# Attention with experts: x resident on chip, and the first query tiles run inside the context stage

### What is the reference?

```python
q = _layernorm(x) @ Wq
k, v = jnp.split(context @ Wkv, 2, axis=-1)
q = layer_norm(q, ln_q_g, ln_q_b)
# split in 8 heads of 64; one null row is put ahead of k and of v
q = jax.nn.softmax(q, axis=-1) * SCALE
k = jax.nn.softmax(k, axis=2)
ctx = jnp.einsum('bhnd,bhne->bhde', k, v)
out = jnp.einsum('bhnd,bhde->bhne', q, ctx)
x = x + layer_norm(out, ln_out_g, ln_out_b) @ Wout
# then, on _layernorm(x): RMS norm, a router over 8 experts, softmax,
# each expert takes its 256 best of the 2048 rows (top_k), fc1, gelu, fc2,
# rows are weighted with the gates and scattered back: x = x + ffn(_layernorm(x))
```

### What was edited?

x and its transpose are loaded whole, in four loads of two batches each, during the context stage; the transpose lies where the experts' weights go later. The high halves of x are made by ScalarE and the low halves by GpSimd, one batch (two tiles) at a time; before, VectorE made both for one tile. The statistics of x stay on VectorE, in groups of three tiles and later of one; the bias is added in x itself by GpSimd in the same groups, so the second load of x for the residual goes away. All queries are split products; before, tiles 0 to 2 were whole. PSUM banks are dealt anew (queries in banks 4 and 5, output in 1 and 2), and the pipeline's steps 0, 1 and 2 run within the context stage after its steps 6, 7 and 8. The attend waits for the kv of its own batch. The mean of the output weights moves from the end of the context stage to its step 4.

```diff
-def steps(n, stages, extra={}):
+def steps(n, stages, extra={}, begin=0, end=None):
 
     lag = max(l for l, _ in stages)
-    for i in range(0, n + lag):
+    for i in range(begin, n + lag if end is None else end):
         for l, stage in stages:
             if 0 <= i - l < n:
                 stage(i - l, (i - l) % 2, (i - l) // 2)
...
-        xT_hi, xT_lo = (w.rearrange("q (p k) n -> q p k n", p=2) for w in
-                        (w2_hi[:, 0, 0:2 * KH, 0:P], w2_lo[:, 0, 0:2 * KH, 0:P]))
+        xT_hi, xT_lo = (w[:].rearrange("q a f h -> q (a f h)").rearrange("q (b k n) -> q b k n", b=NB, k=KH)
+                        for w in (w2_hi, w2_lo))
+
+        xT = [w[:].rearrange("q f n -> q (f n)").rearrange("q (b k n) -> q b k n", b=NB // 2, k=KH) for w in (w1, w2)]
...
-        xT = sba("xT", [P, 4, KH, P])
-        xs = sba("xs", [P, 4, H])
-        xr = sba("xr", [P, 2, H])
-        statx = sba("statx", [P, 2, 6])
+        xs = sba("xs", [P, NT, H])
+        statx = sba("statx", [P, NT, 6])
...
+        parts = [(t, t + 3) for t in range(0, 12, 3)] + [(t, t + 1) for t in range(12, NT)]
+
+        def part_of(t):
+            return t // 3 if t < 12 else t - 8
...
+            def x_load(g):
+
+                half, two = xT[g // 2], slice(2 * (g % 2), 2 * (g % 2) + 2)
+                sp.dma_start(half[:, two], a["xT"][2 * g:2 * g + 2].rearrange("b q k n -> q b k n")).then_inc(s_xT[g], 16)
+                sp.dma_start(xs[:, 4 * g:4 * g + 4, :],
+                             a["x"][2 * g:2 * g + 2].rearrange("b (s q) h -> q (b s) h", q=P)).then_inc(s_xs[g], 16)
...
-            for t in range(4):
-                x_load(t, t % 2, t // 2)
-            for dst, src in late:
-                sp.dma_start(dst, src).then_inc(s_late, 16)
+            x_load(0)
             for b in range(AHEAD + 2, NB):
                 ctx_load(b)
+                x_load(b - AHEAD - 1)
+                if b == AHEAD + 2:
+                    for dst, src in late:
+                        sp.dma_start(dst, src).then_inc(s_late, 16)
+            for dst, src in last:
+                sp.dma_start(dst, src).then_inc(s_last, 16)
+            sp.wait_ge(s_xl, NB)
             w_load(0)
...
-            steps(NB, [(0, keys), (1, k_turn), (0, values), (1, k_times_v)],
-                  {1: query_mean, 2: bias_row, NB: output_mean})
-
-            Q, O = bank[0:2], bank[2:4]
-            TQ, TO, W, X = bank[4:8]
+            Q, O = bank[4:6], bank[1:3]
+            TQ, TO, W, X = bank[6], bank[3], bank[0], bank[7]
...
-                if isinstance(t, int) and t < Q_WHOLE:
-                    x_loaded(pe, t, p, r)
-                    for k in range(KH):
-                        mm = pe.matmul(Q[p][:, :], x_of(xT, t, p)[:, k, :], wq[:, k, :], start=(k == 0),
-                                       stop=(k == KH - 1))
-                    mm.then_inc(s_q, 1)
-                    return
-                if isinstance(t, int) and t == Q_WHOLE:
+                if t == 0:
                     pe.wait_ge(s_wql, KH)
-                pe.wait_ge(s_xl, t - Q_WHOLE + 1)
+                pe.wait_ge(s_xl, r + 1)
+                col = slice(p * P, (p + 1) * P)
                 for k in range(KH):
-                    pe.matmul(Q[p][:, :], xT_hi[:, p, k, :], wq_lo[:, k, :], start=(k == 0), stop=False)
-                    pe.matmul(Q[p][:, :], xT_hi[:, p, k, :], wq_hi[:, k, :], start=False, stop=False)
-                    mm = pe.matmul(Q[p][:, :], xT_lo[:, p, k, :], wq_hi[:, k, :], start=False, stop=(k == KH - 1))
+                    pe.matmul(Q[p][:, :], xT_hi[:, r, k, col], wq_lo[:, k, :], start=(k == 0), stop=False)
+                    pe.matmul(Q[p][:, :], xT_hi[:, r, k, col], wq_hi[:, k, :], start=False, stop=False)
+                    mm = pe.matmul(Q[p][:, :], xT_lo[:, r, k, col], wq_hi[:, k, :], start=False, stop=(k == KH - 1))
...
-                if isinstance(t, int) and t < 2:
-                    pe.wait_ge(s_kv, NB)
+                pe.wait_ge(s_kv, r + 1)
...
+            tile_stages = [(4, o_turn), (0, queries), (7, xn_turn), (3, attend), (2, q_turn), (7, route), (4, project)]
+            steps(NB, [(0, keys), (1, k_turn), (0, values), (1, k_times_v)],
+                  {1: query_mean, 2: bias_row, 4: output_mean,
+                   6: lambda: steps(NT, tile_stages, begin=0, end=1), 7: lambda: steps(NT, tile_stages, begin=1, end=2),
+                   8: lambda: steps(NT, tile_stages, begin=2, end=EARLY)})
             pe.wait_ge(s_kexp, NB)
             pe.wait_ge(s_vs, NB)
-            pe.wait_ge(s_wqc, KH)
-            steps(NT, [(4, o_turn), (0, queries), (7, xn_turn), (3, attend), (2, q_turn), (7, route),
-                           (4, project)])
+            pe.wait_ge(s_keTs, NB)
+            pe.wait_ge(s_kv, NB)
+            steps(NT, tile_stages, begin=EARLY)
...
+            def x_stats(i):
+
+                a0, a1 = parts[i]
+                for t in range(a0, a1):
+                    dve.wait_ge(s_xs[t // 4], 16)
+                    dve.bn_stats(statx[:, t, :], xs[:, t, :]).then_inc(s_xstat, 1)
+                for t in range(a0, a1):
+                    dve.wait_ge(s_xstat, t + 1)
+                    dve.bn_aggr(mvx[:, t, :], statx[:, t, :]).then_inc(s_xaggr, 1)
+                dve.wait_ge(s_xaggr, a1)
+                dve.tensor_scalar(epsx[:, a0:a1, :], mvx[:, a0:a1, 1:2], EPS, EPS, ALU.add, ALU.mult).then_inc(s_eps, 1)
...
+            tile_stages = [(1, q_var), (5, residual), (5, x1_stats), (5, x1_aggr), (1, q_norm), (5, x1_var), (2, q_rec),
+                           (3, o_scale), (1, q_max), (3, o_stats), (7, take_logits), (3, o_aggr), (3, o_var)]
+
+            def first_tiles():
+                dve.wait_ge(s_late, 16 * len(late))
+                steps(NT, tile_stages, begin=1, end=2)
+
+            steps(NB, [(0, k_max), (-1, ctx_split), (1, kv_scale)],
+                  {1: bias_operands, 2: centre_queries,
+                   3: lambda: (bias_output(), gain_output()), 4: lambda: x_stats(0),
+                   5: centre_output, 6: lambda: x_stats(1),
+                   7: first_tiles, 8: lambda: steps(NT, tile_stages, begin=2, end=EARLY)})
+            dve.wait_ge(s_const, CONSTS)
             dve.wait_ge(s_prep, PREP_DONE)
-            steps(NT, [(1, q_var), (5, residual), (0, x_stats), (5, x1_stats), (0, x_aggr), (5, x1_aggr),
-                            (1, q_norm), (0, x_eps), (5, x1_var), (2, q_rec), (-1, x_high), (3, o_scale),
-                            (-1, x_low), (1, q_max), (3, o_stats), (7, take_logits), (3, o_aggr), (3, o_var)],
-                  {NT + 5: lay_table})
+            steps(NT, tile_stages,
+                  {3: lambda: x_stats(2), 5: lambda: x_stats(3), 7: lambda: x_stats(4), 8: lambda: x_stats(5),
+                   9: lambda: x_stats(6), 10: lambda: x_stats(7), NT + 5: lay_table}, begin=EARLY)
...
+            def wq_high():
+                act.wait_ge(s_wqc, KH)
+                for k in range(KH):
+                    act.activation(wq_hi[:, k, :], wq[:, k, :], ACT.Copy).then_inc(s_wqh, 1)
+
+            def x_high(b):
+                act.wait_ge(s_xT[b // 2], 16)
+                act.activation(xT_hi[:, b], xT[b // 4][:, b % 4], ACT.Copy).then_inc(s_xh, 1)
...
+            tile_stages = [(2, q_exp), (4, oT_copy), (7, xnT_copy), (0, q_squares), (6, xn_scale), (2, qT_copy)]
+            steps(NB, [(1, keT_copy), (0, k_exp), (0, v_copy)],
+                  {2: sum_query_rows, 4: lambda: (x_high(0), centre_query_rows()),
+                   5: lambda: (wq_high(), x_high(1)),
+                   6: lambda: (x_high(2), steps(NT, tile_stages, begin=0, end=1)),
+                   7: lambda: (x_high(3), steps(NT, tile_stages, begin=1, end=2)),
+                   8: lambda: (steps(NT, tile_stages, begin=2, end=EARLY), x_high(4))})
+            steps(NT, tile_stages,
+                  {3: lambda: x_high(5), 4: lambda: x_high(6), 5: lambda: x_high(7)}, begin=EARLY)
...
+            def x_low(b):
+                pool.wait_ge(s_xh, b + 1)
+                pool.tensor_tensor(xT_lo[:, b], xT[b // 4][:, b % 4], xT_hi[:, b].bitcast(F32), ALU.subtract)\
+                    .then_inc(s_xl, 1)
+
+            def x_bias(i):
+                a0, a1 = parts[i]
+                pool.wait_ge(s_xstat, a1)
+                pool.tensor_tensor(xs[:, a0:a1, :], xs[:, a0:a1, :], bout[:].unsqueeze(1).to_broadcast([P, a1 - a0, H]),
+                                   ALU.add).then_inc(s_xb, 1)
...
+            tile_stages = [(1, q_root), (1, q_bias), (5, x1_root), (3, o_root)]
+            x_low(0)
+            wq_low()
+            pool.wait_ge(s_prep, PREP_BOUT)
+            x_low(1)
+            x_bias(0)
+            x_low(2)
+            pool.wait_ge(s_late, 16 * len(late))
+            steps(NT, tile_stages, begin=1, end=2)
+            x_low(3)
+            steps(NT, tile_stages, begin=2, end=3)
+            x_low(4)
+            x_bias(1)
+            steps(NT, tile_stages,
```

(107 more changed lines are left out.)

### What did one profiled run look like?

The page is one execution under the profiler, slowest core; times in us unless marked ns, Lnnn a source line. Parts: engine busy times, 40 slices in busy tenths (PEclk is TensorE's granted clock), DMA queues, the critical chain, the costliest instruction groups (busy, mean ns, idle before and its releaser), DMA issues.

```text
span 315.3 us, 5711 instructions
## 1 busy us (share of the span) xinstructions
PE 255.5 (81%) x1827; PEld 231.7 (73%) x1827; DVE 219.3 (70%) x684; ACT 201.1 (64%) x646; POOL 142.7 (45%) x160
## 2 busy tenths in 40 slices
PE   3999998499999999999621121799999999999990
PEld 3889985278888988978410011799999999999980
DVE  0476558769999999986368878334779788795530
ACT  2636574677898989994473000266898798989640
POOL 4420001737777687765269803205442455424322
PEclk9999999879999999999855555589999999999996
DMA  7980350113333434232366531011486775723122
GB/s 220 297 252 20 91 209 0 33 52 105 96 101 113 142 102 138 64 92 94 94 256 202 199 133 29 7 32 37 78 273 183 168 278 119 256 52 35 10 23 33
DMA packets 22864, 37.21 MB, mean 118 GB/s; under 512 B 3506, under 2 KB 19250, under 8 KB 20660
## 3 DMA queue, kind: packets, MB, share of 16 engines
q1 hardware_dynamic: 19764, 32.67, 31.5%
q0 software_dynamic: 3072, 4.20, 8.1%
HBM read 30.56 MB, written 6.29 MB: 117 GB/s over the span
## 4 chain that ended last, share of the span: by engine, by line
PE 55%; DVE 30%; issue 4%; POOL 4%; ACT 3%; DMA 2%; DVEq 0%; SPq 0%; POOLq 0%; ACTq 0%
PE bank L678 5%; PE bank L470 5%; PE bank L679 5%; PE bank L680 5%; PE bank L695 5%; PE bank L696 5%; PE bank L697 5%; DVE hits L945 4%; DVE w_lo L835 3%; DVE nqmax L854 3%; DVE stato L871 2%; DVE zq L849 2%; PE bank L508 2%; DVE os L865 2%; PE bank L632 2%
## 5 line engine op out<-in xcount | busy, mean ns | idle before, releaser
L1171 ACT ACTIVATE zq<-zq,nqmax 128x64 f32<-128x64 f32 x128 | 42.7, 335 | 11.7 <-DVE nqmax L854 11.7
L1349 POOL DMA_INDIRECT out_dram<-ys,idx x16 | 27.8, 1740 | 38.0 <-ACT ys L1256 35.9
L1062 DVE TENSOR_TENSOR hm_lo<-hm,hm_hi 128x512 fp32r<-128x512 f32 x32 | 22.0, 691 | 25.9 <-ACT hm_hi L1247 24.2
L1337 POOL DMA_INDIRECT xe<-xn_rows,idx x16 | 18.7, 1168 | 45.1 <-PE bank L660 15.6
L695 PE MATMUL bank<-w_lo,hm_hi 128*128 128x256 f32 x128 | 37.5, 293 | 0.5 <-DVE hm_lo L1062 0.5
L678 PE MATMUL bank<-xeT_lo,w_hi 128*128 128x256 f32 x128 | 37.4, 292 | 0.0
L679 PE MATMUL bank<-xeT_hi,w_hi 128*128 128x256 f32 x128 | 37.3, 291 | 0.0
L680 PE MATMUL bank<-xeT_hi,w_lo 128*128 128x256 f32 x128 | 37.2, 291 | 0.0
L696 PE MATMUL bank<-w_hi,hm_hi 128*128 128x256 f32 x128 | 36.2, 283 | 0.0
L697 PE MATMUL bank<-w_hi,hm_lo 128*128 128x256 f32 x128 | 36.2, 283 | 0.0
L1239 ACT ACTIVATE hm<-bank,b 128x256 f32<-128x256 f32 x64 | 26.9, 471 | 11.3 <-PE bank L680 10.1
(11 more groups left out here) (190 smaller groups left out, 753.3 us busy)
## 6 DMA issues: line engine op xcount, KB each, us to landing
w<-in_w1T_dram SPq DMA_DIRECT2D x4, 1024.0 KB, 4.9
w<-in_w2T_dram SPq DMA_DIRECT2D x4, 1024.0 KB, 4.9
w_odd<-in_w1T_dram SPq DMA_DIRECT2D x4, 1024.0 KB, 5.0
w_odd<-in_w2T_dram SPq DMA_DIRECT2D x4, 1024.0 KB, 5.2
xT<-in_xT_dram SPq DMA_DIRECT2D x16, 128.0 KB, 2.6
xs<-in_x_dram SPq DMA_DIRECT2D x16, 128.0 KB, 2.4
xr<-in_x_dram SPq DMA_DIRECT2D x16, 128.0 KB, 2.4
out_dram<-x SPq DMA_DIRECT2D x16, 128.0 KB, 2.0
```

The costliest lines, as they stand in the source:

```text
L1062: dve.tensor_tensor(hm_lo[:, 2 * g:2 * g + 2, :], hm[:, 2 * g:2 * g + 2, :], hm_hi[:, 2 * g:2 * g + 2, :].bitcast(F32), ALU.subtract).then ...
L1171: ins = act.activation(part, part, ACT.Exp, bias=nqmax[:, p, h:h + 1], accum_out=qsum[:, p, h:h + 1])
L1349: pool.indirect_dma_start(out_rows, bass.IndirectOffsetOnAxis(ap=idx[:, e, s:s + 1].bitcast(U32), axis=0), ys[:, p, s, :], None, compute_o ...
```

### What were the times without the change?

| | value |
|---|---|
| median of three runs | 317.53 us |
| profiled execution, its own time | 317.44 us |
| its span | 315.3 us |
| PE busy | 255.5 us (81%) |
| PEld busy (weight loads) | 231.7 us (73%) |
| DVE busy | 219.3 us (70%) |
| ACT busy | 201.1 us (64%) |
| POOL busy | 142.7 us (45%) |

### What was expected?

The prediction took TensorE's work to bound the kernel once the gap after the context stage was filled. Its terms, 8.0 + 0.9 - 1.0 + 1.5 = 9.4 us off 317.5, gave 308.1 us, range 303.5 to 312.5.

### What happened to the run time?

New time over old: 1.027, so slower.

The changed kernel takes 325.93 us (median of four runs, 324.72 to 326.99) against 317.48 us, a ratio of 1.027 (95% interval 1.024 to 1.030). The forecast was 308.1. The profiled execution took 325.61 us, its span is 323.5 us.

A forecast was written before the change was run, and what follows sets the result against it.

The forecast's parts named there:

- The first attend, 8.0 us earlier: Between context stage and query tiles: tile 0's attend starts near 56.2 instead of 64.17, counting TensorE's work, 8.0 us off.
- The 1 us for stalls in the context stage: In the context stage, which takes in tiles 0 to 2: 1 us taken off the gain for stalls.
- the two reasons that the forecast named: Context-stage stalls: 1 MB loads of x ahead of context loads; VectorE waiting for ScalarE and GpSimd; 1 us allowed.
- The attend at full clock, 0.9 us: At the attend after the gap: full clock makes it about 1.0 us instead of 1.91, another 0.9 off.
- The steady stage, 0.12 us off for each of 13 tiles: In the steady query tiles: VectorE loses x's split, but TensorE is full, so only 1.5 us in all.
- The strongest way to the other side: In-order queues delay the last five context batches 2 us and more each, GpSimd splits slow tiles: 319 us; slower 0.04.
- the 8.9 us that I gave it: For overlapping first tiles with the context stage: 8.0 us from the earlier attend and 0.9 from its full clock.

### Why was the prediction wrong?

**The cause of the 8.4 us.** The forecast was 308.1 us, 9.4 us less than before; the kernel took 325.9, 8.4 us more than before. Two placements made the loss, neither in the forecast's sum. GpSimd's bias adds, three tiles at a time up to tile 11, stood between the root of the output norm and the root of the next query norm; with those of tiles 3 to 15 put back one tile at a time into their old place, and nothing else changed, the kernel took 321.0 us. The first expert's weights, 2 MB, stood ahead of the residual's stores, in SyncE's list and in the transfer queue; with them loaded later, and nothing else changed, it took 322.1 us. With both the kernel took 317.4 us against 317.2 for the kernel before (ratio 1.0014): that is the whole loss of 325.9.

**The first attend, 8.0 us earlier, since ahead of it only TensorE's work was counted: near 56.2 us instead of 64.17.** This step failed: it started at 60.57, 3.6 us earlier, and of these nothing was left at the first residual (74.25 us against 74.08). Of the 4.4 us that it came late against 56.2, about 2.4 are stalls of the context stage, for which 1 us had been taken off, and about 2.0 are the same products at a lower clock, a term that the forecast put at nothing. From 54.4 to 57.7 us the granted clock was 0.54, so TensorE ran almost all of that time at the lower of its two levels, 1.2 of 2.4 GHz; just before, it had waited 0.47 and 1.37 us. The last product k'v and what followed it up to the attend were spread over 6.2 us without a wait instead of about 4.2.

The stalls come from lists that are worked in order. A tile's queries pass through a chain on four engines (squares, root, norm, bias, maximum, exponentials, turn, copy, attend), and each link waits for the context work ahead of it, and the context work for the links. ScalarE, in the changed kernel, had a high half of x and the squares of a tile in front of the copy that the last product k'v waited 1.37 us for:

```profile
52.62 0.65 ACT L1146 ACTIVATE w_hi<-w 128x512 fp32r<-128x512 f32 x1
53.13 0.61 ACT L1158 ACTIVATE squares<-bank 128x512 bf16<-128x512 f32 x1
...
53.70 0.62 ACT L1124 ACTIVATE keT<-bank 121x512 f32<-121x512 f32 x1
```

With both placements mended, GpSimd's splits of batches 1 to 7 left out and its bias added one tile at a time from tile 0 on, the first attend still started only at 60.02. There the chain itself was the limit: VectorE took up tile 0's norm at 50.8, right behind the kv of batch 6, waited 0.75 us for GpSimd's root and 1.39 for its bias add, and TensorE waited 2.38 us for the exponentials.

**The 1 us for stalls in the context stage.** Too small. Its last product began at 54.38. The old start, 47.44, plus 1.7 us for the mean moved ahead and 2.8 us for two tiles of queries makes 51.9, so the stalls are about 2.4 us. Without any tile work in the stage (the first three steps of the tiles put back behind it) it still began only at 53.55, with two waits of 2.0 us for the exponentials of k. Of the two reasons that the forecast named, loads of x ahead of context loads are not among the waits. VectorE held up by GpSimd is: a small VectorE instruction, in the timeline of the changed kernel, sat until GpSimd was done with its bias of 43.72 to 45.55, and ScalarE's exponentials began only behind it, at 45.60:

```profile
43.81 1.76 DVE L777 TENSOR_TENSOR nulld<-nkmax,nullk 128x4 f32<-128x4 f32 x1
```

Its other executions take 0.16 us. With GpSimd's splits and early bias out of the way it takes 0.16 us every time, and the last product began at 52.49 instead of 54.20.

**The attend at full clock, 0.9 us.** Right for the first attend: 1.05 us instead of 1.91. It did not reach the first residual either.

**The steady stage, 0.12 us off for each of 13 tiles, since TensorE is full there and VectorE loses its split of x.** The wrong side. A step took 6.14 us (98.27 to 104.41, and the two after it) instead of 5.57. I had read VectorE's split of x, 1.1 us a tile, as cost that could only fall. In the kernel before it lay where VectorE would otherwise wait for GpSimd's add of bq. Three instructions of VectorE there, in the kernel before:

```profile
98.98 0.68 DVE L865 TENSOR_TENSOR os<-bank,qrec 128x512 f32<-128x512 f32 x1
99.58 0.89 DVE L835 TENSOR_TENSOR w_lo<-xT,w_hi 128x256 fp32r<-128x256 f32 x1
100.40 0.67 DVE L854 TENSOR_REDUCE nqmax<-zq 128x8 f32<-128x512 f32 x1
```

and in the changed kernel, with the split gone:

```profile
100.16 0.64 DVE L840 TENSOR_TENSOR os<-bank,qrec 128x512 f32<-128x512 f32 x1
101.45 0.69 DVE L829 TENSOR_REDUCE nqmax<-zq 128x8 f32<-128x512 f32 x1 [0.66 <-POOL zq L1295]
```

0.66 of the 1.1 us became a wait at once. The bias and x's statistics (0.7 us, now between the statistics of the output and the next step) did the rest: with the bias of tiles 3 to 15 back in its place a step took 5.79 us, and the steps behind the last of x's statistics 5.05, until VectorE had caught up with TensorE, waited 0.23 us for it, and a step took 5.55. So TensorE's limit was real, and it leaves 0.02 us a tile to gain, not 0.12.

**The strongest way to the other side: lists held up, and GpSimd's splits in the steady stage, 319 us.** Real in part. The context stage stalled by 2.4 us in all, where it had 2 us in each of five batches. For the splits on GpSimd it had 0.3 us a tile; leaving out those from batch 3 on gave 322.8 us instead of 325.9, but 2.6 of these 3.1 us came off because the weights and the store behind them were issued that much sooner. It named the bias only in the context stage, and the weights not at all.

**What the idea was worth.** With the first tiles put back behind the context stage the changed kernel took 330.7 us, so the overlap brought 4.8 of the 8.9 us that I gave it. What was done to x to make it possible uses up the gain: with both placements mended the time is that of before, and with GpSimd's splits and early bias out of the way as well it is 313.3 us, 3.9 below before. That last kernel leaves work out, so it is a bound and no version.

**On the way GpSimd's bias cost its time.** There are two ways, and the traces with the bias of tiles 3 to 15 in its new and in its old place tell them apart. Moved back, the bias lets the last residual start 4.5 us earlier. Of these, 1.8 us are there at tile 0's residual already. They are the root of the queries, which stood behind the bias in GpSimd's list and which VectorE's norm waits for. POOL and VectorE in the changed kernel, and the same norm with the bias moved:

```profile
61.56 1.80 POOL L1309 TENSOR_TENSOR xs<-xs,bout 128x768 f32<-128x768 f32 x1
63.32 0.55 POOL L1291 TENSOR_TENSOR rq<-varq,mhalf 128x1 f32<-128x1 f32 x1
63.91 0.75 DVE L824 SCALAR_TENSOR_TENSOR zq<-bank,rq,gq 128x512 f32<-128x512 f32 x1 [2.29 <-POOL rq L1291]
```
```profile
62.05 0.75 DVE L824 SCALAR_TENSOR_TENSOR zq<-bank,rq,gq 128x512 f32<-128x512 f32 x1 [0.66 <-POOL rq L1291]
```

Another 2.5 us come off at the residuals of tiles 3 to 6 (1.45, then 0.35 three times). There VectorE never waits for the root; only its one-column instruction is longer, 1.78 us and then 0.67 instead of 0.16. This instruction has two SBUF inputs. The Trainium skill, in "SBUF — State Buffer", section "Who interferes with whom", says that a VectorE instruction with two SBUF inputs contends with a GpSimd instruction that reads SBUF, and that the port pair they share is an exclusive lock. The rows agree: GpSimd's add began first, at 96.50, and VectorE's instruction of 1.78 us ended with it, at 98.35 against 98.33.

**On the stores.** The store of the first residual was late twice: SyncE issued it 8.4 us after its residual, since its list first waited for the last split of x, and behind the 2 MB of weights it needed 7.7 us to land, at 90.9, while the median store of this kernel lands in 1.7 us. The second is what made VectorE wait: in 1.7 us it would have landed at about 84.9, an estimate from these rows, and VectorE was ready for it at 88.5. The Trainium skill, in "DMA: Bandwidth & Descriptors", section "Queues, rings and completion order", says that each transfer engine takes the descriptors of one ring in order. The trace agrees, with these 7.7 us against 1.7.

### What carries over to other kernels?

Where the engines' lists are worked in order, price a change of overlap by the chain of one tile through all lists, not by the work of the fullest engine. Instructions that seem to cost may be filling a wait: look at what the engine would wait for without them, and put long instructions of a helper engine beside its partner's long ones, never between two short links. When a buffer gets a second life, look for what its first load is now late and in front of, in the issuing engine's list as well as in the transfer queue. And when leaving out some work brings time back, look where the time came off before calling it that work's price.

### What did the runs show that was not expected?

- VectorE instructions on one to four columns with two SBUF inputs grew from 0.16 to 1.76 and 1.78 us beside GpSimd's 1.83 us adds, and ended with them. One with a single input grew too: `epsx`, on three columns, took 0.82 us at 48.75 beside a split of x, and 0.17 us when that split was left out.
- A piece of 7.7 us in the chain of waits was worth 3.8 us when it was taken out, of which 2.3 lie in the tiles and 1.1 go with the clock behind them: the chain's length is no price.
- The two losses added up in the medians: 4.9 and 3.8 us alone, 8.6 together. In the starts of the last residual they are more together than alone, 4.5 and 2.3 against 8.0 us: with the bias alone moved, VectorE came earlier to the late store and waited 3.7 us for it instead of 2.5.
- Leaving out five splits on GpSimd sped up a store: the residual of tile 2 and the issue of the store that it waits for both came 2.6 us earlier.
